# A token index list made in two parts, so that expert tiles of the first half of the tokens come before the routing of the second half

**Profile.** One profiled execution on the slowest core, in us unless ns is written; L12 is line 12 of the kernel. 1 busy time (PEld: TensorE's weight loads), 2 busy tenths in 40 slices (PEclk: granted clock), 3 DMA queues, 4 the chain that ended last, 5 costly groups with the idle time before them and its releaser, 6 DMA issues.

```text
span 453.5 us, 6918 instructions
## 1 busy us (share of the span) xinstructions
PE 388.1 (86%) x1918; PEld 264.4 (58%) x1919; DVE 305.4 (67%) x792; ACT 225.6 (50%) x416; POOL 206.2 (45%) x230
## 2 busy tenths in 40 slices
PE   8999999999669989876785999878888888888991
PEld 7888888888569979753463544333333333333471
DVE  3498878878949798958843665556554655455992
ACT  3433554554423336667643666556555655546210
POOL 2001201111240029994037777777777777760700
PEclk9999999999869989978668899999999999989996
DMA  6302824413303293303669322221221122171058
GB/s 168 107 1 71 211 83 119 124 56 89 89 2 90 60 292 87 106 9 90 212 268 350 118 56 55 54 52 52 52 52 53 52 52 52 52 46 7 0 132 225
DMA packets 52509, 43.59 MB, mean 96 GB/s; under 512 B 20438, under 2 KB 45732, under 8 KB 52228
## 3 DMA queue, kind: packets, MB, share of 16 engines
q1 hardware_dynamic: 47924, 34.11, 25.9%
q0 software_dynamic: 4416, 9.05, 9.3%
q10 hardware_dynamic: 144, 0.13, 0.1%
HBM read 34.86 MB, written 8.42 MB: 95 GB/s over the span
## 4 chain that ended last, share of the span: by engine, by line
issue 34%; POOL 29%; PE 23%; DVE 7%; ACT 3%; DMA 3%; POOLq 0%; DVEq 0%; ACTq 0%
POOL arena L565 23%; PE P L884 6%; PE P L800 6%; DMA arena<-table,arena 3%; DVE H L1596 2%; POOL rs L512 2%; PE P L932 2%; POOL XN L543 1%; POOL arena L540 1%; PE P L629 1%; PE P L612 1%; PE P L863 1%; PE P L669 1%; PE P L719 1%; DVE arena L1343 1%
## 5 line engine op out<-in xcount | busy, mean ns | idle before, releaser
L565 POOL DMA_INDIRECT arena<-table,arena x138 | 131.5, 953 | 65.4 <-issue 41.4
L1554 DVE TENSOR_TENSOR XN<-XN,P 128x512 f32 x138 | 94.9, 687 | 78.7 <-ACT P L1158 62.2
L884 PE MATMUL P<-w1T,arena 128*128 x276 | 131.4, 613 | 0.0
L1158 ACT ACTIVATE P<-P 128x512 f32<-128x512 f32 x138 | 80.3, 582 | 45.5 <-PE P L884 45.5
L884 PEld LDWEIGHTS P<-w1T,arena 128*128 128x128 f32 x276 | 49.9, 195 | 47.0 <-issue 46.7
L512 POOL TENSOR_TENSOR rs<-ve,mhalf 123x4 f32<-123x4 f32 x16 | 17.9, 1117 | 107.0 <-DVE ve L1212 107.0
L973 ACT ACTIVATE arena<-P 128x492 f32<-128x492 f32 x48 | 27.8, 582 | 50.2 <-PE P L594 50.1
L863 PEld LDWEIGHTS P<-ident,arena 128*128 128x128 f32 x138 | 15.4, 144 | 61.3 <-DMA arena<-table,arena 38.1
L863 PE MATMUL P<-ident,arena 128*128 128x128 f32 x138 | 25.3, 291 | 27.9 <-DMA arena<-table,arena 27.2
L594 PE MATMUL P<-xh,wh 128*128 128x498 f32 x144 | 42.0, 400 | 0.0
L594 PE MATMUL P<-xh,wl 128*128 128x498 f32 x144 | 40.5, 390 | 0.0
(11 more groups left out here) (226 smaller groups left out, 569.8 us busy)
## 6 DMA issues: line engine op xcount, KB each, us to landing
arena<-kpad SPq DMA_DIRECT2D x16, 492.0 KB, 4.0
XN<-table SPq DMA_DIRECT2D x2, 2048.0 KB, 9.0
BIG<-in_L_ffn_w SPq DMA_DIRECT2D x1, 4096.0 KB, 15.6
arena<-in_x SPq DMA_DIRECT2D x16, 224.0 KB
table<-XN SPq DMA_DIRECT2D x4, 896.0 KB
out<-H SPq DMA_DIRECT2D x8, 448.0 KB
arena<-table,arena POOLq DMA_INDIRECT x138, 2.5
arena<-in_L_tok_kernel SPq DMA_DIRECT2D x3, 192.0 KB, 4.0
```

The lines of the kernel that those rows point to most:

```text
L565: pool.indirect_dma_start(out=rows[slot * GG + j], out_offset=None, in_=table[:, :], in_offset=bass.IndirectOffsetOnAxis(ap=idx[:, n:n + 1 ...
L884: nc.tensor.matmul(bank[:, :], stat, w1T[:, bass.ds(e * FF, FF)], start=True, stop=True).then_inc(expert_mm, 1)
L1158: nc.scalar.activation(bank[:, :], bank[:, :], ACT.Silu).then_inc(silu_done, 1)
L1554: v.tensor_tensor(at, at, bank[:, :], ALU.add).then_inc(esum_step, 1)
```

**Timings so far.**

| | us |
|---|---|
| time, median of 3 runs | 457.1 (456.79 to 457.17) |
| the profiled execution's own time | 455.26 |
| its span in the trace | 453.5 |
| PE busy | 388.1 (86%) |
| DVE busy | 305.4 (67%) |
| ACT busy | 225.6 (50%) |
| POOL busy | 206.2 (45%) |
| POOL L565, 138 gathers, busy | 131.5, 953 ns each |
| mean granted TensorE clock | 0.936 |

**Task.**

```python
h = _L0_tok_ref(x, kernel)                      # convolution, gates, scan
h = h + _L0_attn_ref(_layernorm(h), A, B, h0)   # long convolution, gelu
h = h + _L0_ffn_ref(_layernorm(h), gate_weight, w1, w2)

def _L0_ffn_ref(hidden_states, gate_weight, w1, w2):   # 16 experts, FF = 512, top 2
    x = hidden_states.reshape(-1, D)
    top_vals, top_idx = jax.lax.top_k(x @ gate_weight.T, TOP_K)
    routing_w = jax.nn.softmax(top_vals, axis=-1)
    mask = jnp.any(top_idx[:, :, None] == jnp.arange(E)[None, None, :], axis=1)
    h = jax.nn.silu(jnp.einsum('td,efd->tef', x, w1))
    counts = jnp.sum(mask, axis=0)
    h_sum = jnp.einsum('tef,te->ef', h, mask.astype(h.dtype))
    h_mean = h_sum / jnp.maximum(counts, 1)[:, None].astype(h.dtype)
    y_mean = jnp.einsum('ef,edf->ed', h_mean, w2)
    return jnp.einsum('tk,tkd->td', routing_w, y_mean[top_idx])
```

**Change tried.** The list is made in two parts. The first takes the first NA = 46 tiles of the list of quarters 0 and 1; by count these are full whatever the tokens are. The second holds the other 92 tiles, with the picks that did not fit in the first. The one-hots of tiles are made for each part, and the products of the codes run twice. The routing of quarters 2 and 3 stands between the first 12 tiles on TensorE, ScalarE and VectorE. All w1 transposes now come before the first tile. The first 48 gathered tiles go to 48 rows of `XN` without a buffer being used again; from tile 48 on there are 12 buffers in turn. `esum` moves from `XN` to `BIG` (cleared in four pieces as the w1 transposes free it), and the w2 load moves to `XN`, behind the transposes of the first 48 tiles. The table's quarters 2 and 3 are written after the clears.

```diff
+QA = 2
+NA = -(-(2 * QA * QB * T - E * (SLOT - 1)) // SLOT)
+NB = NT - NA
+NEARLY = 12
+UNROLLED = 4 * UNROLL
...
-        w2_sb = BIG[:, 0:E * FF].rearrange("p (e f) -> p e f", e=E)
+        esum = BIG[:, 0:E * FF]
...
-        esum = XN[:].rearrange("p b c -> p (b c)")
+        w2_sb = XN[:].rearrange("p b c -> p (b c)").rearrange("p (e f) -> p e f", e=E)
...
+        def row_of(n):
+            return XN[:, n] if n < UNROLLED else rows[(n - UNROLLED) % GBUF]
...
+            for g in range(QA):
+                write_table(g)
             sp.wait_ge(zero_out, 32)
...
+            clear(7, 8, 16)
+            clear(11, 0, 4)
+            clear(13, 4, 6)
+            clear(15, 6, 8)
+            for g in range(QA, NQ):
+                write_table(g)
+            sp.wait_ge(g_transposed, EARLY_GROUPS)
             sp.dma_start(w2_sb, w2.rearrange("e d f -> d e f")).then_inc(w2_in, 16)
...
             pool.wait_ge(idx_ready, 1)
-            pool.wait_ge(table_out, 2 * NQ * 16)
+            pool.wait_ge(table_out[0], 2 * QA * 16)
             pool.wait_ge(zero_out, 32)
             for g, (first, count) in enumerate(GROUPS):
...
-                if g >= GSLOTS:
+                if g >= EARLY_GROUPS + GSLOTS:
                     pool.wait_ge(g_transposed, g - GSLOTS + 1)
...
+                for n in range(first, first + count):
+                    if n == QA * QB:
+                        pool.wait_ge(table_out[1], 2 * (NQ - QA) * 16)
+                    if n == NA:
+                        pool.wait_ge(idx_ready, 2)
+                    gather(n, g)
...
             ranks(1)
-            for m in range(0, 6):
+            totals(1, 2 * QA)
+            for m in range(0, 4):
                 w1_transposes(m)
             pe.wait_ge(match_ok, 1)
             bit_transposes(0)
             matches(0)
+            tile_base(1)
+            for m in range(4, 7):
+                w1_transposes(m)
             picks(0)
             pick_transposes(0)
-            for m in range(6, 10):
-                w1_transposes(m)
-            ranks(2)
             bit_transposes(1)
             matches(1)
+            tile_experts(1, NA)
             picks(1)
             pick_transposes(1)
...
+            for m in range(7, 10):
+                w1_transposes(m)
+            codes(1, P[4], HBA, 2 * QA, 0)
+            for m in range(10, E):
+                w1_transposes(m)
...
+            ranks(2)
+            pe.wait_ge(ring_read, W1_AT[E - 1] + 1)
+            transposes_of(0)
+            transposes_of(1)
+            expert_of(0)
+            expert_of(1)
             bit_transposes(2)
             matches(2)
+            expert_of(2)
+            picks(2)
+            pick_transposes(2)
+            expert_of(3)
+            ranks(3)
+            transposes_of(2)
+            expert_of(4)
+            expert_of(5)
             bit_transposes(3)
...
+            codes(2, P[7], HBB, NCHUNK, 4 * QA)
+            expert_of(10)
+            transposes_of(4)
+            expert_of(11)
+            for n in range(NEARLY, UNROLLED):
+                if n % GG == 0:
+                    transposes_of(n // GG + 1)
+                expert_of(n)
```

More of the change, by code:

```diff
@@ L60 @@
 BITS = 8
-assert NT % GG == 0 and UNROLL % GBUF == 0 and NT <= 256
+assert NT % GG == 0 and UNROLL % GBUF == 0 and NT <= 256 and NA <= UNROLLED
 def groups():
@@ L196, in build @@
         VTb = carve(NCHUNK, 128, dt=BF16)
-        HBx = carve(NCHUNK, NT + 2, dt=BF16)
-        rows = [G[:, n] for n in range(GBUF // 2)] + [arena[:, at + n * D:at + (n + 1) * D] for n in range(GBUF // 2)]
-        assert GBUF // 2 * D <= NCHUNK * 128
+        HBx = carve(2 * NCHUNK * NB, dt=BF16)
+        HBA = HBx[:, 0:4 * QA * NA].rearrange("p (k c n) -> p k c n", k=2, c=2 * QA)
+        HBB = HBx.rearrange("p (k c n) -> p k c n", k=2, c=NCHUNK)
+        rows = [G[:, n] for n in range(GBUF - NCHUNK)] + [arena[:, at + n * D:at + (n + 1) * D] for n in range(NCHUNK)]
         cntP = carve(NCHUNK, dt=BF16)
@@ L297, in build @@
         hank_ready = sem("hank_ready")
-        table_out = sem("table_out")
+        table_out = [sem(f"table_out{n}") for n in range(2)]
         zero_out = sem("zero_out")
@@ L365, in build @@
         eid_ready = sem("eid_ready")
[L366 removed]
+        gathered = [sem(f"gathered{n}") for n in range(EARLY_GROUPS)]
         g_transposed = sem("g_transposed")
@@ L461, in _, with write_table @@
             tv = table[TROW:, :].rearrange("(b t) d -> t b d", t=TROW)[0:T]
-            for g in range(NQ):
+            def write_table(g):
                 sp.wait_ge(xn2_act, g + 1)
@@ L554, in _, with gather @@
             norms(3)
+            def gather(n, g):
+                pool.indirect_dma_start(
+                    out=row_of(n), out_offset=None, in_=table[0:(QA * QB + 1) * TROW, :] if n < NA else table[:, :],
+                    in_offset=bass.IndirectOffsetOnAxis(ap=idx[:, n:n + 1], axis=0),
+                ).then_inc(gathered[g if g < EARLY_GROUPS else (g - EARLY_GROUPS) % GSLOTS], 16)
             pool.wait_ge(idx_ready, 1)
-            pool.wait_ge(table_out, 2 * NQ * 16)
+            pool.wait_ge(table_out[0], 2 * QA * 16)
             pool.wait_ge(zero_out, 32)
             for g, (first, count) in enumerate(GROUPS):
-                slot = g % GSLOTS
-                if g >= GSLOTS:
+                if g >= EARLY_GROUPS + GSLOTS:
                     pool.wait_ge(g_transposed, g - GSLOTS + 1)
[L563 to L568, removed]
+                for n in range(first, first + count):
[4 more added lines that the diff above has]
+                    gather(n, g)
             pool.wait_ge(esum_step, NT)
@@ L661, in ranks @@
             def ranks(q):
-                bank = PK[q % 2]
+                bank = PK[q]
                 both = bank[0:T, :].rearrange("p (k n) -> p k n", k=2)
[L665 to L670, removed]
                 pe.wait_ge(mask_ready, q + 1)
@@ L675, in ranks @@
                 mm.then_inc(count_mm, 1)
+                if q >= 2:
+                    pe.wait_ge(rank_read, q)
+                    pe.wait_ge(bitsT_ready, q)
                 nc.tensor.matmul(bank[0:T, :], trib[0:T, 0:T], mask[0:T, q].unsqueeze(1).to_broadcast([T, 2, QW]),
-                                 start=(q == 0), stop=False)
+                                 start=True, stop=False)
+                for c in range(2 * q):
+                    nc.tensor.matmul(bank[0:T, :], spread(c, T), samef[:].unsqueeze(1).to_broadcast([128, 4, 128]),
+                                     start=False, stop=False)
                 pe.wait_ge(count_ready, q + 1)
@@ L807, in _, with totals, tile_base, tile_experts @@
             pe.wait_ge(pool_const, 4)
+            def totals(nth, chunks):
+                for c in range(chunks):
+                    mm = nc.tensor.matmul(total_at, samef[:], cntP[:, c:c + 1], start=(c == 0), stop=(c == chunks - 1))
+                mm.then_inc(total_mm, 1)
+            def tile_base(nth):
+                pe.wait_ge(tiles_ready, nth)
+                nc.tensor.matmul(base_at, befe[:], tilesb[:, nth - 1:nth], start=True, stop=True).then_inc(tile_base_mm, 1)
+            def tile_experts(nth, n):
+                pe.wait_ge(ends_ready, nth)
+                nc.tensor.matmul(eid_at[:, 0:n], onef[0:E - 1, 0:1], ends[:, 0:n], start=True, stop=True).then_inc(eid_mm, 1)
@@ new lines, in codes @@
+            def codes(nth, bank, HBs, chunks, before):
+                pe.wait_ge(eid_ready, nth)
+                for c in range(chunks):
+                    pe.wait_ge(VT_ready, c + 1)
+                    for k, part in enumerate((VTa, VTb)):
+                        pe.wait_ge(HB_ready, before + 2 * c + k + 1)
+                        mm = nc.tensor.matmul(bank[:, 0:HBs.shape[-1]], part[:, c], HBs[:, k, c],
+                                              start=(c == 0 and k == 0), stop=(c == chunks - 1 and k == 1))
+                mm.then_inc(code_mm, 1)
@@ new lines, in g_transposes, with transposes_of @@
+            def g_transposes(g, landed, sources):
+                pe.wait_ge(landed[0], landed[1])
+                if not (isinstance(g, int) and g < 1):
+                    pe.wait_ge(GT_ready, g)
+                for j, src in enumerate(sources):
+                    mm = nc.tensor.transpose(PT[:, j * SLOT:(j + 1) * SLOT], src, ident[:])
+                mm.then_inc(g_transposed, 1)
+            def transposes_of(g):
+                if g >= len(GROUPS):
+                    return
+                first, count = GROUPS[g]
+                slot = g if g < EARLY_GROUPS else (g - EARLY_GROUPS) % GSLOTS
+                users = [i for i in range(g + 1) if i == slot or (i >= EARLY_GROUPS and (i - EARLY_GROUPS) % GSLOTS == slot)]
+                g_transposes(g, (gathered[slot], 16 * sum(GROUPS[i][1] for i in users)),
+                             [row_of(n) for n in range(first, first + count)])
@@ new lines, in _, with expert @@
```

(248 more changed lines are left out.)

200 lines of the change are left out of this document (67 added, 133 removed).

**Estimate beforehand.** The prediction took GpSimd's gathers, at 1.25 us a tile, as the bound, with TensorE's end nearly meeting theirs. From 457.1 us it took 20 for the earlier first list and added 2 for waits: 439 us, range 432 to 448.

**After the run.** The edit saved 1.4% of the run time.

| | before | after |
|---|---|---|
| time, median, us | 456.95 | 451.21 |
| ratio, with 95% interval | | 0.986 (0.983 to 0.989) |
| the profiled execution's own time, us | 455.26 | 450.98 |
| span, us | 453.5 | 449.0 |
| first gather starts, us | 232.87 | 209.97 |

The change is faster by 1.4%, some 6 us, where 18 were forecast. The first gather came 22.9 us earlier, the last one only 3.3 us. One of the four executions after the change (456.13 us) was in a slower state of the chip, and the ratio leaves it out.

What follows compares the result with a forecast made beforehand.

Steps and rivals of the forecast that it cites:

- The first list: Index list that lets GpSimd's first 46 gathers start: forecast at about 212.5 us, 20 us earlier than before.
- 1.25 us a gather: GpSimd's pace in issuing gathers, one per tile: 0.94 us each plus 0.30 us of issue.
- GpSimd doesn't stop there.: GpSimd after the first 46 gathers: next list needed at 270 us, estimated there at 250 to 260 us.
- the second list: Index list for the gathers after the first 46: needed 57 us after the first list, estimated at 250 to 260 us.
- if those are done by 260 us, the other 126 at 2.90 us for three end at 382 us: TensorE's end: tiles 0 to 11 and the interleaved second-half routing done by 260 us, then 126 tiles until 382 us.
- the gathers' 385 us: Forecast end of the gathers on GpSimd, close to TensorE's 382 us, so that the two limits nearly meet.
- 2 us for waits between them: Allowance for waits between the gathers and TensorE, taken off the 20 us gain.
- the price of 2.90 us: TensorE's assumed time for three tiles, applied to the 126 tiles after the first 12.
- The routing between the tiles: Second half's routing on TensorE between tiles 0 to 11, assumed done by 260 us.
- this landing, at 406.7 us: End of the gathers in the kernel before: the last one read as landing at 406.7 us, closing sums at 417.83 us.
- The case called slower: Interleaved routing stalls all engines, tile 11 ends near 295 us, TensorE sets the end: 460 us, chance 0.05.
- the same: Outcome for the whole kernel in which its time counts as unchanged: chance 0.02.

**Why the prediction was wrong.**

The main cause of the small gain: after the change TensorE's stream of tiles sets the end, and it became hardly earlier. TensorE began tile 12 at 265.5 us, 2.9 us later than before, and needed 1.14 us a tile from there to its last product at 409.6 us; the prediction had tile 12 at 260 us, 0.97 us a tile and an end at 382 us. The 22.9 us by which the gathers began earlier went into waiting for TensorE: GpSimd stood still for 16.8 us at tile 60, because from tile 48 on only 12 gather buffers are used in turn. Five traces with 48 own buffers show it (us):

| kernel | tile 48 transposed | gather 60 goes on | closing sums start | closing sums less tile 48 | span |
|---|---|---|---|---|---|
| the change | 305.01 | 305.78 | 411.79 | 106.8 | 449.0 |
| second half's routing at once, then the tiles | 304.67 | 305.43 | 411.52 | 106.9 | 448.9 |
| the same, six banks for tiles 0 to 11 | 303.63 | 304.40 | 410.61 | 107.0 | 448.0 |
| routing at once, first gather 17.9 us later | 306.87 | 307.64 | 413.77 | 106.9 | 451.3 |
| the change with half the columns in tiles 12 to 47 | 296.85 | 297.61 | 405.45 | 108.6 | 441.0 |

The end follows tile 48 on TensorE, not the first gather: with the first gather 17.9 us later the span grew by 2.4 us, and with half of TensorE's work in 36 tiles it fell by 8.0 us. In that last kernel only 6.3 of the 8.2 us reach the closing sums; the rest of the span's gain is a faster clock in the closing products.

- **The first list.** Forecast at about 212.5 us, found at 209.7. That step held. So did 1.25 us a gather, but for a few gathers that took longer (1.32 over the first sixty).
- **"GpSimd doesn't stop there."** The prediction looked only for the second list, forecast at 250 to 260 us and found at 260.8, in time for tile 46. It left out the other thing GpSimd waits for, a free buffer. Its own numbers held a stop, though a short one: gather 60 was due at 212.5 + 60 x 1.25 = 287.5 us, and the transposes of tile 48, which come eleven groups of three after the first product of tile 12, at 260 + 11 x 2.90 = 292 us.
- **The failed step: "if those are done by 260 us, the other 126 at 2.90 us for three end at 382 us".** From this the prediction took it that TensorE's end nearly meets the gathers' 385 us, and set 2 us for waits between them. Measured, tile 12 began 5.5 us later and the 126 tiles took 144.1 us instead of 122, 3.43 us for three. TensorE ended at 409.6 us, 27.6 us later than priced, so it was the limit by far. The ring of 12 buffers, which the prediction left out too, turned this into GpSimd's stop, but is not what costs the time: with 60 own buffers instead of 48 the stop still took 14.7 us and the closing sums began 1.0 us earlier.
- **What the price of 2.90 us left out.** It is the spacing of two rows within a block of 12 tiles. Between two blocks TensorE issues nothing for some 1.8 us, as in these lines after the change:

```profile
316.96 2.74 PE L891 MATMUL P<-w1T,arena 128*128 x6
321.58 0.54 PE L867 MATMUL P<-ident,arena 128*128 128x128 f32 x3 [1.88 <-issue]
...
330.68 2.74 PE L891 MATMUL P<-w1T,arena 128*128 x6
335.26 0.54 PE L867 MATMUL P<-ident,arena 128*128 128x128 f32 x3 [1.84 <-issue]
```

  One block takes 335.26 - 321.58 = 13.7 us, 1.14 a tile. TensorE can outrun the gathers' 1.25 us by 0.11 us a tile, not by 0.28 as the prediction had it. Tiles 12 to 47 went no faster: from the first product of tile 12 to the transposes of tile 48 it took 39.5 us, where eleven groups at 2.90 are 32. Gaps of 2.20 and 1.06 us lie in this stretch, and two groups of products took 4.25 and 4.53 us instead of 2.74, at granted clocks of 0.66 and 0.62 instead of 1.00, each behind some 2 us without work on TensorE:

```profile
265.54 4.25 PE L891 MATMUL P<-w1T,arena 128*128 x6 [1.89 <-DVE BIG L1627]
...
281.47 4.53 PE L891 MATMUL P<-w1T,arena 128*128 x6 [2.20 <-DVE BIG L1627]
...
296.53 2.84 PE L891 MATMUL P<-w1T,arena 128*128 x6 [1.06 <-ACT arena L1206]
```

- **The routing between the tiles.** It was taken to fill gaps. It did not: with the routing of the second half at once and the tiles behind it the kernel took 451.4 us, the changed one 451.2. Interleaved, the second list comes 18 us later (260.8 against 242.6 us), and tile 12 at the same time (265.5 against 266.1).
- **Where the 6 us come from.** In the traces the closing sums start 6.0 us earlier. From the first product of tile 12 to the last of tile 137 TensorE took 144.1 us after and 153.0 before, 8.9 us less, since it waited 3.1 us for gathers instead of 21.7, while 12.5 us of gaps at the heads of blocks of 12 tiles came out, of which 0.2 us had shown before; the later start of tile 12 takes 2.9 of this back. Of the 6.0 us, 2.7 lie between the last gather and the closing sums (12.6 us before, 9.9 after). On the chain this is one landing: the gather of tile 134 landed 5.2 us after its issue at 401.48 before, and 2.4 us after its issue at 398.13 after the change. These lines of TensorE before show that it waited for it, although the products ahead ran at a low clock (0.62):

```profile
401.91 4.47 PE L884 MATMUL P<-w1T,arena 128*128 x6
406.70 0.55 PE L863 MATMUL P<-ident,arena 128*128 128x128 f32 x3 [0.32 <-DMA arena<-table,arena]
```

  Why that landing was slow before is not shown, and neither is that the change cured it. The prediction read this landing, at 406.7 us, as that of the last gather, which was issued at 405.22; no term of its sum hangs on it.
- **The chances.** The case called slower, in which TensorE sets the end, had the right limit, but for another reason: tile 11 was to end only near 295 us, and it ended before tile 12 began at 265.5. A gain of 1.4% is less than 2%, so it counts as the same, to which the prediction gave 0.02.

The Trainium skill's "Runtime: NRT & Kernel Launch", section "Instruction fetch mechanics", gives about 200 ns a register for the register loads that the runtime puts in, and says that a taken branch whose target is not among the pages already fetched stalls the instruction fetch. If the first figure held for the 12 expert numbers loaded at the head of each block here, they would cost, as an estimate, 2.4 us; the trace's 1.81 to 1.88 us in the loop are of that size. The branch is not needed for such a gap: with the routing at once, TensorE issues nothing for 2.40 us before tile 0, where 12 numbers are loaded in straight code. What share the branch has in the loop is not shown.

**What to carry to other kernels.**

When a producer is started earlier, work out first when its consumer would end at its own pace; the gain ends there, however early the producer is. Then follow the producer's lead to each point where a buffer is used again, with the consumer's measured progress there. A pace is read over a whole turn of the loop, not between two rows inside it, and waits that the old limit covers come out when it is gone. Work put between the steps of a latency-bound chain only helps if the chain does not wait for it; here it moved the second list 18 us back.

**What was not expected of the hardware.**

- A gather of 128 rows of 512 bytes keeps GpSimd for 0.94 us wherever the rows go, but a few take up to 1.82 us. At 220.52, 272.70 and 274.69 us, where they took 1.82, 1.69 and 1.82 us, the DMA engines were little busy (a share of 0.15 to 0.17), so other traffic does not explain them; the cause is open.
- The third gather after the change took 6.45 us to land, while the clears of `esum` kept the DMA engines busy, and later ones took 2.42 to 2.48 us, by the chain of waits. Other traffic is not the only cause of a slow landing: before the change the gather issued at 401.48 us took 5.18 us, and no other transfer of data ran between 396 and 410 us. The Trainium skill's "Perfetto Trace Analysis", section "DMA Instruction — SWDGE (GPSIMD)", says that such an instruction's recorded end is the last descriptor written, not the data's arrival; the trace agrees, 0.94 us recorded against 2.42 us to landing.
- The first six matmuls of the closing sums, of the same shape, took 4.52 us after the change and 2.84 us with 60 own buffers. The granted clock was 0.62 in the first stretch, in part at 1.2 GHz, and 1.00, that is 2.4 GHz, in the second; both came after 2.2 us without work on TensorE. So 1.7 us of the 2.7 us that 60 buffers gained in the profiled spans are clock, not buffers.
